# Cross attention: scores on 32 contraction rows in four banks, values placed by DMA

## The diff under test

Scores: a matmul now contracts one strip of 32 features (four heads) and there are four of them, on the four strips, each into a bank of its own. The queries are therefore expanded 4-fold (`qbd` has 4 x 32 columns a sequence), by one GpSimd instruction per tile instead of four. The first two matmuls wait for the first two exponentials of the sequence before, the other two for the last two. Values: the copies by ScalarE and GpSimd are gone; VectorE's transpose writes in another order, eight DMAs per tile, issued by SyncE, put the values on the block diagonal, and the stationary operand of the value matmuls reads columns 64 elements apart. The columns of the value weights are permuted on the host to suit, and the rows of the output weight no longer are. SyncE's loop is unrolled, and the next context load is issued behind the value DMAs.

```diff
-        self.VB = [sb(f"vb{n}", [P, BT * 256 // 32, J, G, DH]) for n in range(2)]
+        self.VB = [sb(f"vb{n}", [P, 2, J * DH, BT * 256 // 32 // 2 * G]) for n in range(2)]
...
-        qbd = [sb(f"qbd{n}", [P, BT, J * G, S]) for n in range(2)]
+        qbd = [sb(f"qbd{n}", [P, BT, J, S]) for n in range(2)]
...
+            def move_values(t, p, h):
+
+                sp.wait_ge(s["v_turned"], 2 * t + h + 1)
+                wait(sp, s["pv_done"], 4 * (t - 1))
+                for j in range(J):
+                    r = slice(32 * j, 32 * j + 32)
+                    sp.dma_start(VB[p][r, h, DH * j:DH * j + DH, :], VS[r, h, :, :]).then_inc(s[f"v_moved{h}"], 16)
+
             load_context(sp, s, B, W, 1)
-            with sp.Fori(2, T) as t:
-                load_context(sp, s, B, W, t)
+            for t in range(T):
+                for h in range(2):
+                    move_values(t, t % 2, h)
+                if t + 2 < T:
+                    load_context(sp, s, B, W, t + 2)
...
-            def queries(t, p, b):
+            def queries(t, p):
 
                 wait(pool, s["pair_scored"], 8 * (t - 1))
                 nc.gpsimd.tensor_tensor(
-                    qbd[p][:, b, :, :],
-                    QT[:, ds(P * t + S * b, S)].unsqueeze(1).broadcast_to([P, J * G, S]),
-                    con["qmask"].unsqueeze(2).broadcast_to([P, J * G, S]), ALU.mult).then_inc(s["qbd_ready"], 1)
+                    qbd[p][:, :, :, :],
+                    QT[:, ds(P * t, P)].rearrange("p (b q) -> p b q", b=BT).unsqueeze(2).broadcast_to([P, BT, J, S]),
+                    con["qmask"].unsqueeze(1).unsqueeze(3).broadcast_to([P, BT, J, S]),
+                    ALU.mult).then_inc(s["qbd_ready"], 1)
...
-            def spread_values(t, p, h, quadrants=ACT_QUADS):
-
-                wait(act, s["pv_done"], 4 * (t - 1))
-                act.wait_ge(s["v_turned"], 2 * t + h + 1)
-                for g in quadrants:
-                    r = slice(32 * g, 32 * g + 32)
-                    nc.scalar.copy(VB[p][r, 2 * h * KB:2 * (h + 1) * KB, :, g, :].rearrange("p k j d -> p (k j) d"),
-                                          VS[r, 2 * h * KB:2 * (h + 1) * KB, :].rearrange("p k (j d) -> p (k j) d", j=J)
-                                   ).then_inc(s["v_act"], 1)
...
-                wait(dve, s["v_act"], NA * (2 * (t - 1) + h + 1))
-                wait(dve, s["v_pool"], 2 * (t - 1) + h + 1)
-                nc.vector.transpose(VS[:, 2 * h * KB:2 * (h + 1) * KB, :].rearrange("p k d -> p (k d)"),
-                                    VT[:, 2 * h:2 * h + 2, :].rearrange("p c k -> p (c k)")).then_inc(s["v_turned"], 1)
+                wait(dve, s[f"v_moved{h}"], 16 * J * t)
+                nc.vector.transpose(VS[:, h, :, :].rearrange("p d (k g) -> p k d g", g=G),
+                                    VT[:, 2 * h:2 * h + 2, :].rearrange("p c (k l) -> p (c k) l", l=32)).then_inc(s["v_turned"], 1)
...
-                for j in range(J):
-                    wait(pe, s["exp_done"], 4 * (n - 1) + j + 1)
-                    last = nc.tensor.matmul(sc[j // 2][:, j % 2, 0:KV],
-                                            qbd[p][:, b, G * j:G * (j + 1), :], KT[p][:, b, 0:KV],
+                for g in range(G):
+                    r = slice(32 * g, 32 * g + 32)
+                    if g % 2 == 0:
+                        wait(pe, s["exp_done"], 4 * (n - 1) + g + 2)
+                    last = nc.tensor.matmul(sc[g // 2][:, g % 2, 0:KV], qbd[p][r, b, :, :], KT[p][r, b, 0:KV],
                                             start=True, stop=True)
...
-                    for j in range(J):
-                        last = nc.tensor.matmul(oacc_v[p][32 * j:32 * j + 32, cols], VB[p][:, KB * b + kb, j, :, :],
-                                         probsT[q][:, j, 32 * kb:32 * kb + 32], start=(kb == 0),
+                    for g in range(G):
+                        last = nc.tensor.matmul(oacc_v[p][32 * g:32 * g + 32, cols], VB[p][:, b // 2, :, G * (KB * (b % 2) + kb) + g],
+                                         probsT[q][:, g, 32 * kb:32 * kb + 32], start=(kb == 0),
                                          stop=(kb == KB - 1))
```

More of the change, by code:

```diff
@@ L23 @@
 EPS = 1e-5
-ACT_QUADS, POOL_QUADS = (0, 1, 2), (3,)
 def wait(eng, sem, value):
@@ L182, in cross_semaphores @@
              "concat_ready", "out_mm", "x_updated", "k_mm", "k_ready", "v_mm", "v_copied", "v256_ready",
-             "v_turned", "v_act", "v_pool", "xb_ready")
+             "v_turned", "v_moved0", "v_moved1", "xb_ready")
     return {n: cx.enter_context(nc.semaphore(f"{name}_{n}")) for n in names}
@@ L216, in before @@
                 pool.wait_ge(zeroed, n + 1)
-                nc.gpsimd.memset(B.VB[n][:, :, :, :, :], 0.0).then_inc(zeroed, 1)
+                nc.gpsimd.memset(B.VB[n][:, :, :, :], 0.0).then_inc(zeroed, 1)
             pool.wait_ge(zeroed, 3)
@@ L246, in cross_attention @@
     biased = "bias" in W
-    NA = len(ACT_QUADS)
     KB = 256 // 32
@@ L255, in cross_attention @@
         QT = sb("qt", [P, T * P])
-        qbd = [sb(f"qbd{n}", [P, BT, J * G, S]) for n in range(2)]
+        qbd = [sb(f"qbd{n}", [P, BT, J, S]) for n in range(2)]
         KT = [sb(f"kt{n}", [P, BT, KVP]) for n in range(2)]
         VT = sb("vt", [P, BT, 256])
-        VS = sb("vs", [P, BT * KB, J * DH])
+        VS = sb("vs", [P, 2, DH, 2 * KB * G])
         v256 = [sb(f"v256{n}", [P, BT]) for n in range(2)]
@@ L291, in _ @@
+            load_context(sp, s, B, W, 1)
+            for t in range(T):
[3 more added lines that the diff above has]
+                    load_context(sp, s, B, W, t + 2)
         @block.gpsimd
         def _(pool):
-            def spread_values(t, p, h, quadrants=POOL_QUADS):
-                wait(pool, s["pv_done"], 4 * (t - 1))
-                for g in quadrants:
-                    r = slice(32 * g, 32 * g + 32)
[L298 to L302, removed]
@@ L312, in _ @@
             pool.wait_ge(s["q_ready"], 4)
[L313 to L316, removed]
+            queries(0, 0)
             split_high(nc, pool, s, B, 1, 1)
@@ L319, in _ @@
             pool.wait_ge(s["ctx_split"], 4)
-            for h in range(2):
-                wait(pool, s["v_pool"], h)
-                spread_values(0, 0, h)
             def tile(t, p, first, last):
@@ L329, in tile @@
                     wait(pool, s["rl_done"], n - 1)
[L331 to L344, removed]
                     pool.wait_ge(s["exp_done"], 4 * n + 4)
@@ L349, in tile @@
                     pool.wait_ge(s["rsum_ready"], n + 1)
-                    pool.wait_ge(s["spread_ready"], 2 * n + 1)
                     nc.gpsimd.tensor_tensor(
@@ L353, in tile @@
                         rsum[q][:, :].unsqueeze(2).broadcast_to([P, J, G * DH]), ALU.mult).then_inc(s["spread_ready"], 1)
-                    if b == 0 and not first:
-                        pool.wait_ge(s["spread_ready"], 2 * n + 2)
[L356 to L375, removed]
+                    if b == 0 and not last:
+                        queries(t + 1, 1 - p)
+                    if b == 1 and splits:
+                        split_high(nc, pool, s, B, t + 2, p)
+                    if b == 2 and splits:
+                        pool.wait_ge(s["spread_ready"], 2 * n + 2)
+                        split_low(nc, pool, s, B, t + 2, p)
+                        pool.wait_ge(s["ctx_split"], 2 * t + 6)
             tiles(pool, tile)
@@ L432, in tile @@
                         (key_copies if b % 2 else value_copies)(t + 1, 1 - p, b // 2)
[L434 to L438, removed]
             tiles(act, tile)
@@ L567, in score @@
                 n = 4 * t + b
-                pe.wait_ge(s["qbd_ready"], n + 1)
+                pe.wait_ge(s["qbd_ready"], t + 1)
                 pe.wait_ge(s["k_ready"], n + 1)
-                for j in range(J):
-                    wait(pe, s["exp_done"], 4 * (n - 1) + j + 1)
-                    last = nc.tensor.matmul(sc[j // 2][:, j % 2, 0:KV],
-                                            qbd[p][:, b, G * j:G * (j + 1), :], KT[p][:, b, 0:KV],
+                for g in range(G):
[3 more added lines that the diff above has]
+                    last = nc.tensor.matmul(sc[g // 2][:, g % 2, 0:KV], qbd[p][r, b, :, :], KT[p][r, b, 0:KV],
                                             start=True, stop=True)
-                    if j % 2:
+                    if g % 2:
                         last.then_inc(s["pair_scored"], 1)
@@ L582, in weigh @@
                 pe.wait_ge(s["p_transposed"], 2 * n + 2)
-                pe.wait_ge(s["v_act"], NA * (2 * t + b // 2 + 1))
-                pe.wait_ge(s["v_pool"], 2 * t + b // 2 + 1)
+                pe.wait_ge(s[f"v_moved{b // 2}"], 16 * J * (t + 1))
                 if b == 0:
@@ L1581, in _ @@
                     norms.take(nc, X, t)
-CONSTS = (("ident", P), ("qmask", J * G), ("rowmask", P), ("eye4", S), ("causal", E_H * S), ("rank", 9), ("ones", P), ("before", P), ("lower", 81),
```

(12 more changed lines are left out.)

## What the kernel has to compute

```python
qh = (q @ Wq + bq).reshape(B, LQ, HEADS, D_K).transpose(0, 2, 1, 3)
kh = (k @ Wk + bk).reshape(B, LKV, HEADS, D_K).transpose(0, 2, 1, 3)
vh = (v @ Wv + bv).reshape(B, LKV, HEADS, D_K).transpose(0, 2, 1, 3)
scores = jnp.einsum('bhqd,bhkd->bhqk', qh, kh) * scale
attn = jax.nn.softmax(scores, axis=-1)
out = jnp.einsum('bhqk,bhkd->bhqd', attn, vh)
concat = out.transpose(0, 2, 1, 3).reshape(B, LQ, D_MODEL)
return concat @ Wo + bo
```

## The kernel as it stood

| | before |
|---|---|
| time, median of 3 runs (lowest, highest) | 1192.41 us (1190.66, 1194.68) |
| span of the profiled execution | 1197.8 us |
| TensorE matmuls busy | 973.7 us (81%) |
| TensorE weight loads busy | 830.2 us (69%) |
| VectorE busy | 850.5 us (71%) |
| ScalarE busy | 635.5 us (53%) |
| GpSimd busy | 651.2 us (54%) |

### One profiled run, no edit

One profiled execution on the slowest core, in us unless ns is written; L12 is line 12 of the kernel. 1 busy time (PEld: TensorE's weight loads), 2 busy tenths in 40 slices (PEclk: granted clock), 3 DMA queues, 4 the chain that ended last, 5 costly groups with the idle time before them and its releaser, 6 DMA issues. The chain is left out here.

```text
span 1197.8 us, 38794 instructions
## 1 busy us (share of the span) xinstructions
PE 973.7 (81%) x13804; PEld 830.2 (69%) x13805; DVE 850.5 (71%) x1875; ACT 635.5 (53%) x2008; POOL 651.2 (54%) x702
## 2 busy tenths in 40 slices
PE   3799999987799999969698589999999744529983
PEld 2677778776688888855498378877887533519872
DVE  6678787777788888865364768878888756375544
ACT  2788888986323322314241378888888521304330
POOL 4888888884211111112474388888888223017773
PEclk9899999999899999987799699999999767559997
DMA  7110111100300000001012511110110000101124
GB/s 231 37 37 21 35 35 35 35 18 3 158 1 1 0 0 0 0 1 36 13 50 70 213 38 39 36 35 25 28 35 19 3 1 0 36 7 47 50 48 131
DMA packets 24375, 48.15 MB, mean 40 GB/s; under 512 B 4656, under 2 KB 16432, under 8 KB 23664
## 3 DMA queue, kind: packets, MB, share of 16 engines
q1 hardware_dynamic: 20336, 39.08, 11.0%
q0 software_dynamic: 3968, 8.13, 2.7%
HBM read 39.99 MB, written 7.21 MB: 39 GB/s over the span
## 5 line engine op out<-in xcount | busy, mean ns | idle before, releaser
L428 ACT ACTIVATE x_probs<-x_sc,x_nmax 128x257 f32<-128x257 f32 x512 | 236.0, 474 | 66.4 <-DVE x_nmax L495 63.8
L572 PE MATMUL x_sc<-x_kt,x_qbd 128*128 128x257 f32 x1024 | 252.1, 390 | 4.1 <-ACT x_probs L428 2.6
L503 DVE STREAM_TRANSPOSE x_probsT<-x_probs 128x512 f32<-128x512 f32 x256 | 179.5, 701 | 83.1 <-ACT x_probs L428 80.0
L572 PEld LDWEIGHTS x_sc<-x_kt,x_qbd 128*128 128x128 f32 x1024 | 179.1, 191 | 38.9 <-ACT x_probs L428 13.9
L495 DVE TENSOR_REDUCE x_nmax<-x_sc 128x2 f32<-128x514 f32 x256 | 164.7, 673 | 22.0 <-PE x_sc L572 21.2
L307 POOL TENSOR_TENSOR x_qbd<-x_qt,consts 128x512 f32<-128x512 f32 x128 | 136.1, 1063 | 43.5 <-DVE x_qt L449 11.4
L408 ACT COPY cross_vb<-x_vs 32x512 f32<-32x512 f32 x192 | 117.3, 611 | 3.2
L591 PE MATMUL x_oacc<-x_probsT,cross_vb 128*32 128x32 f32 x8192 | 98.0, 199 | 11.7 <-DVE x_probsT L503 10.8
L428 ACT ACTIVATION_READ_ACCUMULATOR x_probs<-x_sc,x_nmax 128x1 f32 x512 | 103.8, 203 | 0.0
L558 PE MATMUL x_pj<-cross_ctx_hl,cross_whi 128*128 128x258 f32 x256 | 81.7, 340 | 25.9 <-POOL cross_ctx_hl L204 23.9
L1190 POOL DMA_INDIRECT f_rows<-inbox,source x62 | 62.9, 1014 | 70.2 <-POOLq L926 48.4
(11 more groups left out here) (219 smaller groups left out, 2059.5 us busy)
## 6 DMA issues: line engine op xcount, KB each, us to landing
cross_ctx_raw<-in_ctx SPq DMA_DIRECT2D x64, 258.0 KB, 3.8
w<-in_f_w SPq DMA_DIRECT2D x1, 3456.0 KB, 13.0
w<-in_f_w SPq DMA_DIRECT2D x1, 3072.0 KB, 10.1
inbox<-rows SPq DMA_DIRECT2D x2, 1024.0 KB, 5.1
rows<-f_outbox SPq DMA_DIRECT2D x8, 256.0 KB, 4.3
w<-in_f_w SPq DMA_DIRECT2D x1, 1728.0 KB, 18.7
a_wqkv<-in_a_wqkv SPq DMA_DIRECT2D x1, 1536.0 KB, 8.9
w<-in_f_w SPq DMA_DIRECT2D x1, 1536.0 KB, 13.3
```

The source lines that it names most:

```text
L428: nc.scalar.activation(probs[q][:, j, :], sc[j // 2][:, j % 2, 0:KV], ACT.Exp, bias=nmax[q][:, j:j + 1], accum_out=sums[q][:, j:j + 1]).th ...
L503: nc.vector.transpose(probsT[q][:, 2 * h:2 * h + 2, :], probs[q][:, 2 * h:2 * h + 2, 0:256]).then_inc(s["p_transposed"], 1)
L572: last = nc.tensor.matmul(sc[j // 2][:, j % 2, 0:KV], qbd[p][:, b, G * j:G * (j + 1), :], KT[p][:, b, 0:KV], start=True, stop=True)
```

## Expected

It took TensorE and VectorE as nearly coinciding limits in cross-attention; with TensorE relieved, VectorE's 0.3 us less a sequence times 128 gives about 40 us. It predicted 1150 us, range 1115 to 1185.

## Measured

The kernel now needs 0.98% more time.

| | before | after |
|---|---|---|
| time, median of 4 runs each (lowest, highest) | 1193.55 us (1190.66, 1198.26) | 1207.49 us (1204.32, 1212.65) |
| ratio to before, 95% interval | | 1.0098 [1.0054, 1.0142] |
| span of the profiled execution | 1197.8 us | 1201.7 us |
| TensorE matmuls busy | 973.7 us | 1005.7 us |
| VectorE busy | 850.5 us | 847.0 us |

The kernel became about 1% slower, where about 4% less was forecast. The loss lies in the cross attentions: from the first score matmul to the last value matmul the two stages took 261.9 and 259.5 us before, and 264.7 and 265.8 us after, 9.1 us more together.

A forecast was written before the change was run, and what follows sets the result against it.

The forecast's parts named there:

- 0.45 had been forecast: VectorE's idle before transposes in cross-attention: 0.73 us a sequence falls to about 0.45, one exponential pair behind each maximum.
- the 40 that were forecast as gain: VectorE's path in cross-attention: 0.3 us less a sequence, times 128, about 40 us, once TensorE no longer binds.
- 0.9 forecast: Score matmuls on separate 32-row strips into separate banks overlap: an estimated 0.9 us a sequence instead of 1.96.
- The value DMAs have slack: The DMA replacing the value copies in cross-attention was said to have more than a block of slack.
- The forecast 3.65 to 3.7 us a sequence: Cross-attention sequence time set by VectorE: 3.2 us busy plus 0.45 idle, down from 4.0 us.
- TensorE's relief: TensorE in cross-attention saves 1.1 us a sequence through the overlapping score matmuls.
- the other side: Strided weight loads slow value matmuls fourfold, 0.76 to 3.0 us a sequence: about 1300 us; chance of slower 0.17.

## Looking back

### Why the prediction was wrong

**Main cause.** The columns of the stationary values lie 64 elements (256 bytes) apart in the new layout, and reading them so costs about what the change saves. With that undone alone, the changed kernel took 1181.06 us instead of 1207.49; with that alone put into the kernel before, it took 1302.7 us instead of 1197.27.

**How it costs.** Two effects of the same reads were measured. The value matmuls went from 0.76 to 1.80 us a sequence, which cancels the 1.05 us that the scores saved on TensorE. And ScalarE's exponentials went from 474 to 668 ns, which lengthens the wait that sets VectorE's pace: maximum, two exponentials, transpose. VectorE idled 0.82 us a sequence for them, where 0.45 had been forecast, and 0.49 was measured with the stride undone. The difference to the forecast, 0.37 us times 128 sequences, is 47 us, about the 40 that were forecast as gain. In the changed kernel this second effect is the one on the path: leaving out 0.5 us of other matmuls a sequence brought nothing (1214.26 us), and with contiguous values and TensorE's value matmuls at 1.96 us, longer than with the stride, the kernel took 1181.53 us. TensorE's length is the next limit, close behind: in one window of 160 us a sequence took 4.10 us in the changed kernel, 3.90 with contiguous values and long value matmuls, and 3.64 with contiguous values and short ones. So of the 0.46 us that both effects cost there, the long value matmuls take 0.26 by themselves and the slowed exponentials 0.20 on top.

**What was right.** Scores on four 32-row strips overlap: 1.96 to 0.91 us a sequence, 0.9 forecast. ScalarE, rid of its copies, starts its exponentials straight behind the maxima. The value DMAs have slack: in the changed kernel nothing waited for one, and a DMA landed in a median of 2.0 us. They do not slow ScalarE either: with the stride undone they ran unchanged, and exponentials were back at 473 ns. The forecast 3.65 to 3.7 us a sequence (VectorE's busy 3.2 and an idle of 0.45) was met there too, with 3.64 us at full clock, of which VectorE was busy 3.12 and idled 0.49 for exponentials; estimated from that, 0.46 us less than the changed kernel's 4.10 us in the same window, times 128, would make 1207 - 59 = 1148 us, where 1150 was forecast.

**The step that failed.** The forecast's sum put VectorE's idle at 0.45 us a sequence and TensorE's relief at 1.1 us, and held the stride at nothing. It named the stride only as the way to the other side, by TensorE's time alone ("TensorE needs 2.3 us more and saves 1.1"). The measured lengthening was 1.04 us, less than half of that, but enough to take the relief back; and the forecast had nothing for the stride's effect on ScalarE. That "one exponential pair behind each maximum, an idle of about 0.45 us" would stay took an exponential to last as long as before, while it went from 474 to 668 ns beside the strided loads, and the idle to 0.82 us.

**What else was missing.** The granted clock. With the stride undone it fell from 2.4 to 1.2 GHz at about 81 us, in a stretch in which TensorE waited for exponentials (busy 3.34 of the 4 us from 76 to 80), and the work went slower there: 575 matmul records in 32 us at 0.50, 3554 in 160 us at 1.00, so 18 against 22 a microsecond. The granted clock was 0.83 from 60 to 290 us, 0.95 from 700 to 880 and 0.57 from 880 to 930, some 140 us at 1.2 GHz in all, which at these rates cost about 27 us, an estimate. That is most of the way from 1148 to the measured 1181 us. What made the clock fall is not shown. In the changed kernel itself the clock stood at 1.00 from 60 to 290 us and at 0.99 from 690 to 945: there the clock explains nothing.

The Trainium skill, TensorE: Matmul & The Clock Gate, Part 3, gives a measured speedup of 3.07 times for four row tiles of 32 rows and 512 columns; here, at 257 columns and with a wait between two pairs, it was 1.96 / 0.91 = 2.2 times, and no run here has 512. The Trainium skill, SBUF — State Buffer, in Door 1, says that accesses which each cross to a new 16-byte line pay a penalty, and that four 32-bit floats are as far as one can stride for free; the stride of 64 agrees, with 1.80 against 0.76 us.

### What to carry to other kernels

When a layout change moves stride from a copy into an operand that TensorE loads as weights, price it as part of the sum: here, at 256 bytes, the one stride tried, it cost TensorE's own time and the time of engines that used the on-chip memory meanwhile. Read the busy share of an engine together with who waits for it: a TensorE busy 97.85% was not what VectorE waited for, and a mean duration that differs from the same instruction's before (668 against 474 ns) was the clue. And where TensorE is relieved, look at its granted clock before counting the gain.

### What the runs showed of the hardware

- Strided weight reads by TensorE slowed ScalarE and GpSimd: exponentials 474 to 668 ns (768 in the kernel before with the stride alone), GpSimd's low context split 2383 to 3208 ns (3271). VectorE's transposes, which hardly met the loads in the changed kernel (703 ns against 701), were slowed where they did: 1.02 us for one in the kernel before with the stride alone, 748 ns on average there. VectorE's maxima, which read the accumulators, did not change (671 and 669 ns). Longer value matmuls without stride (1.96 us a sequence) did not do it: 474 ns. So it is the reads at that stride, not TensorE's being busy. Which part of the memory is shared was not tried. The Trainium skill, SBUF — State Buffer, in SBUF: two separate sides, says that TensorE and ScalarE never wait on another engine there; for ScalarE these runs show otherwise.
- The granted clock was lower in kernels that did the same work with shorter matmuls: a mean of 0.769 to 0.827 with the shorter score matmuls alone, 0.818 to 0.866 with the stride undone, about 0.91 in the kernel before and 0.911 to 0.913 with the stride undone and value matmuls of 128 columns. It was low as well, 0.810 to 0.819, with 19 strips of value matmuls, where TensorE stood up to 2.5 us in their middle. What brings it down was not isolated: with the stride undone it fell at about 81 us, and from 720 to 880 us it stood at 1.00 though TensorE was idle for 11.52 of the 160 us.
- With 19 strips of value matmuls instead of 8, each of TensorE's 13 stops of more than 0.4 us between 70 and 250 us ended 1.2 to 1.6 us after a packet of the instruction queue had ended; that queue moved 60 packets from 60 to 290 us, against 11 in the changed kernel.
